# Switch weights folded into the value and output projections of an attention layer

## What was changed

The mean and the scale of the second norm are linear in the token or a factor per token, so the logits can be had without the normalised token. The switch weights are centred (multiplied by I - 1/192) and appended to the output projection and, through it and the value projection, to the values: the projections give eight more columns, which are the unscaled logits. The tokenizer stores the standard deviation beside each token (193 numbers a row), which brings the value columns back to the residual's scale on GpSimd. Second norm rows, transposes and logit matmuls disappear from attention; the expert stage normalises its rows on ScalarE instead of VectorE. Token tiles become 128 and 68 rows in place of twice 98, and the lists of all engines are put in a new order. Residuals get two buffers.

```diff
 # tokenizer
-                act.activation(sd[:, s:s + 1], mv[:, s, 1:2], ACT.Sqrt, bias=eps[:]).then_inc(rooted, 1)
+                act.activation(hs[:, s, D:D + 1], mv[:, s, 1:2], ACT.Sqrt, bias=eps[:]).then_inc(rooted, 1)
...
-            def store_copied(r, s):
-                sp.wait_ge(h_copied, r * RING + (s + 1))
+            def store_rooted(r, s):
+                sp.wait_ge(rooted, r * RING + (s + 1))
                 store(r * RING + s, s)
...
 # attention, SyncE
-            def next_residual(p):
-                sp.wait_ge(xf_turned, p * 2)
-                load_residual(p)
+            def load_residual(p, par):
+                for t, rows in enumerate(CHUNKS):
+                    sp.dma_start(hres[0:rows.stop - rows.start, par, t::2, E:],
+                                 h_dram[rows, bass.ds(p * 2, 2)]).then_inc(res_in[par], 16)
+            def next_residual(p, par):
+                sp.wait_ge(res_added, p * 2 - 2)
+                load_residual(p, par)
...
 # attention, TensorE
-                product(lambda side: bank[0:CHUNKS[side].stop - CHUNKS[side].start, side, 0:H * DV],
+                product(lambda side: bank[0:CHUNKS[side].stop - CHUNKS[side].start, side, 0:H * DV + E],
...
-                for t in range(2):
+                for t, rows in enumerate(CHUNKS):
                     for m in range(NP):
-                        ins = pe.matmul(m_bank[0:HALF, t * D:(t + 1) * D], cc[:, par, m, i, t * HALF:(t + 1) * HALF],
+                        ins = pe.matmul(m_bank[0:rows.stop - rows.start, t * (E + D):(t + 1) * (E + D)], cc[:, par, m, i, rows],
                                         wo[:, m], start=(m == 0), stop=(m == NP - 1))
-            def turn(tail, i):
-                pe.wait_ge(xf_ready, tail * 2 + (i + 1))
...
-                        ins = pe.transpose(m_bank[0:DC, c * N + t * HALF:c * N + (t + 1) * HALF],
-                                           xf[:, i * 2 + t, c * DC:(c + 1) * DC], ident[0:HALF, 0:HALF])
-            def logits(tail):
-                pe.wait_ge(xfT_copied, tail * 2 + 2)
...
+            def fold_switch():
+                for k in range(3):
                     for c in range(ND):
-                        ins = pe.matmul(m_bank[0:HALF, t * E:(t + 1) * E],
-                                        xfT[:, t // 2, c, t % 2 * HALF:(t % 2 + 1) * HALF], sw[:, c],
+                        ins = pe.matmul(m_bank[:, k * E:(k + 1) * E], centre[:, c, k * 128:(k + 1) * 128], sw[:, c],
                                         start=(c == 0), stop=(c == ND - 1))
+                ins.then_inc(centred, 1)
+                pe.wait_ge(centred_kept, 1)
+                for m in range(NP):
+                    pe.matmul(o_bank[:, m * E:(m + 1) * E], woT[:, 0, m * 128:(m + 1) * 128], wv[:, 1, H * DV:],
+                              start=True, stop=False)
...
             def pair(r, par):
                 p = r * 2 + par
                 now, gated, added, routed = live(p), live(p - 1), live(p - 2), live(p - 3)
                 if now:
                     pe.wait_ge(x_in[par], r * 16 + 16)
-                    project(p, par, 0, False)
-                    project(p, par, 1, True)
+                    project(p, par, 0, True)
                 if gated:
                     scores(p - 1, 1 - par, 2, 0)
                 if now:
-                    project(p, par, 2, True)
-                if gated:
-                    scores(p - 1, 1 - par, 2, 1)
+                    project(p, par, 1, False)
                 if added:
                     project_out(p - 2, par, 0)
                 if gated:
+                    scores(p - 1, 1 - par, 2, 1)
+                if now:
+                    project(p, par, 2, False)
+                if gated:
                     outputs(p - 1, 2)
-                if now:
-                    project(p, par, 3, False)
                 if added:
                     project_out(p - 2, par, 1)
                 if now:
+                    project(p, par, 3, True)
                     scores(p, par, 0, 0)
                     if not later(p):
                         pe.wait_ge(weights_in, ALL_IN)
+                        fold_switch()
                     values(p, par, 0, False)
+                if routed:
+                    prefix(p - 3)
                 if gated:
                     group_statistics(p - 1)
-                if routed:
-                    prefix(p - 3)
-                if now:
+                if now:
+                    values(p, par, 1, True)
                     scores(p, par, 0, 1)
-                    values(p, par, 1, False)
-                    gates(p, par, 0, True)
+                    gates(p, par, 0, False)
                     project(p, par, 4, True)
                     scores(p, par, 1, 0)
                     outputs(p, 0)
-                if added:
-                    turn(p - 2, 0)
-                if now:
                     project(p, par, 5, True)
                     scores(p, par, 1, 1)
-                if added:
-                    turn(p - 2, 1)
-                if now:
                     gates(p, par, 1, True)
                     outputs(p, 1)
-                if added:
-                    logits(p - 2)
...
 # attention, ScalarE: copy_xfT and normalize_rows are removed
...
 # attention, GpSimd
+            def scale_logits(r, p, par):
+                pool.wait_ge(v_copied, p * 2 + 2)
+                pool.wait_ge(res_in[par], r * 32 + 32)
+                pool.tensor_tensor(hres[:, par, :, 0:E], v[:, :, :, H * DV:].rearrange("p i t e -> p (i t) e"),
+                                   hres[:, par, :, E + D:].broadcast_to([128, 4, E]), ALU.mult).then_inc(z_scaled, 1)
...
 # attention, VectorE
-                dve.tensor_tensor(row[:, par, at, 0:D], m_bank[0:HALF, 0:2 * D].rearrange("p (t f) -> p t f", t=2),
-                                  hres[:, at], ALU.add).then_inc(res_added, 1)
+                dve.tensor_tensor(row[:, par, at, 0:MEAN], m_bank[:, 0:2 * MEAN].rearrange("p (t f) -> p t f", t=2),
+                                  hres[:, par, at, 0:MEAN], ALU.add).then_inc(res_added, 1)
...
-                dve.wait_ge(z_made, tail + 1)
-                chain.link(dve.tensor_tensor(z[:], m_bank[0:HALF, 0:4 * E].rearrange("p (t e) -> p t e", t=4), swb[:], ALU.add))
+                chain.link(dve.tensor_tensor(z[:], row[:, par, :, 0:E], ny[:, 2 * NP:].unsqueeze(2).broadcast_to(wide), ALU.mult))
+                chain.link(dve.tensor_tensor(z[:], z[:], swb[:], ALU.add))
...
 # experts: normalize moves from VectorE's list to ScalarE's, ahead of each group's gelu
-                    ins = dve.tensor_scalar(xf[:, s, t], rows[:, s, t, 0:D], rows[:, s, t, D:D + 1],
-                                            rows[:, s, t, D + 1:D + 2], ALU.subtract, ALU.mult)
+                    ins = act.activation(xf[:, s, t], rows[:, s, t, 0:D], ACT.Identity, bias=rows[:, s, t, D:D + 1],
+                                         scale=rows[:, s, t, D + 1:D + 2])
...
-    h_dram = nc.dram_tensor("h_rows", (HALF, 2, B, D), F32, kind="Internal").ap()
+    h_dram = nc.dram_tensor("h_rows", (N, B, D + 1), F32, kind="Internal").ap()
```

More of the change, by code:

```diff
@@ L90, in constants @@
     steps[PSTEPS:] = 2.0 ** np.arange(ISTEPS - 1, -1, -1)
-    tid = (np.arange(NT)[None, :] * HALF + np.arange(HALF)[:, None]).astype(f)
+    at = np.arange(NT)
+    here = np.arange(128)[:, None] + at[None, :] % 2 * 128
+    tid = np.where(here < N, at[None, :] // 2 * N + here, EMPTY).astype(f)
+    expert = np.broadcast_to(np.arange(E, dtype=f) / f(E), (128, 4, E)).copy()
+    pick = expert.copy()
+    pick[N - 128:, 1::2] = -1.0
+    centre = (np.eye(D) - 1.0 / D).astype(f)
+    centre = np.concatenate([centre[:, LOW:], centre[:, :128], centre[:, :LOW], centre[:, 128:]], axis=1)
     NK = -(-TOKENS // G)
@@ L100, in constants @@
         "c_halves": np.repeat(np.repeat(np.eye(2, dtype=f), PARTS, axis=0), 64, axis=1),
-        "c_before": np.triu(np.ones((HALF, HALF), f), 1),
-        "c_steps": np.broadcast_to(steps, (HALF, PSTEPS + ISTEPS)).copy(),
+        "c_before": np.triu(np.ones((128, 128), f), 1),
+        "c_steps": np.broadcast_to(steps, (128, PSTEPS + ISTEPS)).copy(),
         "c_tid": tid,
-        "c_region": np.broadcast_to(regs, (HALF, E)).copy(),
-        "c_expert": np.broadcast_to(np.tile(np.arange(E, dtype=f) / f(E), 4), (HALF, 4 * E)).copy(),
+        "c_region": np.broadcast_to(regs, (128, E)).copy(),
+        "c_expert": expert.reshape(128, -1), "c_pick": pick.reshape(128, -1),
+        "c_centre": centre.reshape(ND, DC, 384).transpose(1, 0, 2).reshape(DC, -1).copy(),
         "c_fill": fill,
@@ L370, in count @@
                 dve.wait_ge(h_copied, r * RING + (s + 1))
-                chain.link(dve.bn_stats(st[:, s], hs[:, s]), alone)
+                chain.link(dve.bn_stats(st[:, s], hs[:, s, 0:D]), alone)
                 dve.bn_aggr(mv[:, s], st[:, s]).then_inc(counted, 1)
@@ L537, in attend @@
```

(154 more changed lines are left out.)

233 lines of the change are left out of this document (95 added, 138 removed).

## The program it belongs to

```python
h = tokenize(x, ...)                                   # (64, 196, 192)
h = h + attention(_layernorm(h), ...)                  # 6 heads, xPos, decay mask, group norm, gate, Wo
h = h + ffn(_layernorm(h), switch_w, switch_b, ...)
# in attention
V = (x @ Wv).reshape(B, T, H, DV)
...
return normed * gate @ Wo
# in ffn
probs = softmax(xf @ switch_w + switch_b)              # xf: the normalised tokens
prob_max, routes = max(probs), argmax(probs)           # expert of each token, its weight
...                                                    # each expert takes its 1960 best tokens
y = where(keep, expert(xf), xf)
out = y * prob_max
```

## Where the time went without the edit

| | |
|---|---|
| Time, median of three (lowest to highest) | 2065.08 us (2064.55 to 2068.95) |
| Profiled execution: its time, its span | 2072.44 us, 2069.9 us |
| TensorE matmuls (PE), share of the span | 1931.2 us, 93% |
| VectorE (DVE) | 1472.9 us, 71% |
| GpSimd (POOL) | 1006.5 us, 49% |
| ScalarE (ACT) | 793.1 us, 38% |

### Profiler output for the unedited kernel

How to read it: one execution, slowest core, us unless ns; L and a number is a source line. 1 busy time by engine, 2 the same in 40 slices (tenths; PEclk the granted TensorE clock), 3 DMA queues, 4 the chain that set the end, 5 groups by cost and what they waited for, 6 DMA issues and landing times. The chain is left out here.

```text
span 2069.9 us, 43440 instructions
## 1 busy us (share of the span) xinstructions
PE 1931.2 (93%) x13068; PEld 1358.5 (66%) x13068; DVE 1472.9 (71%) x4267; ACT 793.1 (38%) x1880; POOL 1006.5 (49%) x677
## 2 busy tenths in 40 slices
PE   6889789999999999999999999999739999899997
PEld 3444346666666666666666666666528878788886
DVE  6888736777777777777777778777537777566664
ACT  4666523434334334344343343443312322233332
POOL 0000066667666766766676667667212322334343
PEclk8666689999999999999999999999769999999999
DMA  9999720101001001001010010010055555566662
GB/s 355 373 366 362 250 99 9 35 21 31 29 23 37 20 26 34 20 26 34 20 34 25 24 36 20 26 34 12 28 164 164 189 168 163 178 220 216 212 217 70
DMA packets 133504, 226.06 MB, mean 109 GB/s; under 512 B 33722, under 2 KB 102023, under 8 KB 133262
## 3 DMA queue, kind: packets, MB, share of 16 engines
q1 hardware_dynamic: 118126, 203.09, 28.7%
q0 software_dynamic: 13904, 20.84, 3.1%
q10 hardware_dynamic: 1360, 1.00, 0.2%
HBM read 179.77 MB, written 37.23 MB: 105 GB/s over the span
## 5 line engine op out<-in xcount | busy, mean ns | idle before, releaser
L979 POOL TENSOR_TENSOR att_swapped<-att_swapped,att_sin_t 128x784 f32<-128x784 f32 x192 | 356.1, 1854 | 422.1 <-ACT att_swapped L868 421.5
L984 POOL TENSOR_TENSOR att_rot<-att_rot,att_swapped 128x784 f32<-128x784 f32 x192 | 355.2, 1850 | 68.0 <-DVE att_rot L1029 55.2
L656 PE MATMUL pj<-att_x,att_wqk 128*128 128x392 f32 x768 | 295.4, 514 | 0.0
L1679 ACT ACTIVATE ffn_hid<-ffn_h,ffn_b 128x256 f32<-128x256 f32 x336 | 134.9, 474 | 345.2 <-PE ffn_h L1599 343.9
L1029 DVE TENSOR_TENSOR att_rot<-pj,att_cos_t 128x784 f32<-128x784 f32 x192 | 183.1, 966 | 108.1 <-ACT att_swapped L868 108.1
L1705 POOL DMA_INDIRECT out<-ffn_y,ffn_token x112 | 128.0, 1143 | 269.9 <-DVE ffn_y L1453 245.2
L868 ACT ACTIVATE att_swapped<-pj 128x784 f32<-128x784 f32 x192 | 157.3, 822 | 232.9 <-PE pj L656 123.1
L726 PEld LDWEIGHTS s_bank<-att_rot 64*128 64x128 f32 (+1 forms) x3072 | 206.0, 163 | 58.1 <-issue 10.6
L1612 PE MATMUL ffn_o<-ffn_w,ffn_hid 128*128 128x192 f32 x1344 | 230.9, 329 | 0.0
L726 PE MATMUL s_bank<-att_rot 64*128 64x196 f32 (+1 forms) x3072 | 214.8, 279 | 7.5 <-DVE att_sm L1039 6.4
L990 POOL DMA_INDIRECT dispatched<-att_row,att_slot_i x128 | 123.0, 961 | 199.9 <-DVE att_slot_i L1170 165.6
(11 more groups left out here) (161 smaller groups left out, 2996.4 us busy)
## 6 DMA issues: line engine op xcount, KB each, us to landing
tok_patches<-in_patches SPq DMA_DIRECT2D x98, 768.0 KB, 5.9
ffn_w<-in_w SPq DMA_DIRECT2D x112, 576.0 KB, 4.8
att_x<-xT SPq DMA_DIRECT2D x32, 392.0 KB, 3.1
ffn_rows<-dispatched SPq DMA_DIRECT2D x56, 196.0 KB, 2.8
h_rows<-tok_hs SPq DMA_DIRECT2D x98, 96.0 KB, 5.0
att_hres<-h_rows SPq DMA_DIRECT2D x64, 147.0 KB
ffn_b<-in_b SPq DMA_DIRECT2D x56, 96.0 KB, 5.7
ffn_fix_rows<-dispatched SPq DMA_DIRECT2D x24, 196.0 KB, 2.5
```

The costliest lines, as they stand in the source:

```text
L656: ins = pe.matmul(out(side), lhs(side, slice(0, 128), 1 - side, side), rhs(side, slice(0, 128), 1 - side, side), start=first, stop=not first)
L979: pool.tensor_tensor(swapped[:, n % 2], swapped[:, n % 2], sin_t[:, n % 2].unsqueeze(2).broadcast_to([128, 2, 2, N]), ALU.mult).then_inc(q ...
L984: pool.tensor_tensor(dst, dst, swapped[:, n % 2], ALU.add).then_inc(qk_rotated, 1)
L1679: act.activation(hid[:, s, m], h_out(m), ACT.Gelu, bias=b1[:, s, m:m + 1]).then_inc(h_active, 1)
```

## Forecast, written ahead of the run

The prediction took TensorE to bound attention: 2.15 us a pair over 32 pairs saves 69 us, the drain about 8, and the start adds about 4. It forecast 1992 us from 2065.08, range 1965 to 2025.

## On the chip

Run time went down by 2.7%.

The changed kernel takes 2012.0 us (median of four, 2007.67 to 2014.24) against 2066.56 us (four runs): a ratio of 0.9733, 95% interval 0.9711 to 0.9755, so 54.6 us less where 73 were forecast (1992 from 2065.08). The profiled execution took 2007.67 us, its span is 2005.6 us.

The account below looks back on a forecast made before the run.

Parts of the forecast that it names:

- The work removed from TensorE: Attention loop: logit matmuls and transposes leave TensorE, 2.4 us a pair; net of added columns 2.15, x 32 = 69 us.
- With over 70 us free in 300 none of them should take over: Attention: ScalarE loses work, VectorE and GpSimd gain one small operation each; none of the three should become the bound.
- In the experts TensorE stays the bound; moving the normalisation is neutral: Experts stage: TensorE still bounds it, so normalising rows on ScalarE instead of VectorE changes nothing.
- The drain: Between attention and experts: a shorter chain of normalise, transpose, copy and logits should save about 8 us.
- The start: Kernel start: folding of the weights and its loads add about 4 us.
- The tokenizer's longer rows: DMA-bound tokenizer: rows of 772 instead of 768 bytes may add a few us.
- The way to the other side: 772-byte rows slow the first 280 us by a tenth, attention keeps 37.5 us a pair: about 2090 us; slower 0.04.
- a ring of swaps, rotations and residual loads: Attention loop, in the slower case: this ring holds the loop at its 37.5 us a pair.

## Afterwards

### Why the prediction held for the time and not for its parts

The main cause of the 54.6 us is the work that TensorE lost in attention: put back alone it cost 31 us. About a third is VectorE's relief in the experts: undone alone it cost 18 us. The prediction said faster, 1992 us in a range of 1965 to 2025; it was 2012.0. Two errors of opposite sign stand behind that, and it was luck that they made up for each other: with the normalisation of the experts' rows back on VectorE, which the prediction took to be neutral, the kernel took 2032.63 us, 0.9819 of the kernel before, which is about 2028 us from the 2065.08 of the forecast and outside the range.

**The work removed from TensorE: right.** The prediction reckoned 2.15 us of TensorE's time a pair, 2.4 us removed less some columns that came back, and a little more from the order. With two items moved in VectorE's list a pair takes 35.29 us against 37.72, which is 2.43 us. With eight transposes and eight logit matmuls put back as dead work the kernel took 2045.65 us instead of 2012, and pairs returned to 37.9 to 38.0 us. Less the 0.52 us that TensorE waits in each of these, the removed work is worth 2.15 us a pair, somewhat under the 2.4 forecast; what else changed in TensorE's list made up for it with 0.28 us net of the new columns.

**"With over 70 us free in 300 none of them should take over": the step that failed.** It read room from busy shares. VectorE is busy 227.6 us of 300 after the change, much as before, and still TensorE waited for it: 0.5 us in each pair and 1.40 us more in each second one. VectorE works its list in order, and a free quarter of its time is of no use where the one operation that TensorE needs, the "straightening" that empties a PSUM bank, stands behind others. The new list has four small operations on older logits (2.1 us) ahead of the straightening that frees the first bank, and 3.0 us of weights and row statistics ahead of another; in each of the two places one operation of 0.2 us takes about 1.5 and ends with a multiplication of GpSimd. And at the end of each pass of its loop VectorE stands 3.1 us. So pairs took 36.82 us instead of 35.29, and the loop gave 38.1 us in the traces instead of 69. With the logit shift and the row statistics moved behind the straightenings, and nothing else, the kernel took 1974.95 us, 40 us less: the missing part of the forecast, and a little more, is in these two places.

**"In the experts TensorE stays the bound; moving the normalisation is neutral": wrong, by 18 us.** TensorE was the bound of the stage's late groups only (8.58 us a group before and after). In the first 24 groups VectorE also searches for the experts' limits, a chain of short operations that hands work to TensorE and waits for its sums. Its normalisation of 0.67 us stood in that chain, and TensorE waited 0.5 us for it in three groups of four (11.8 us over 18 waits, one of them 3.4 us long, which stays after the change). When the limits were then fetched, VectorE waited 8.8 us for a DMA with the normalisation of the next rows behind it in its list, and TensorE lost 5.9 us. With the same work on ScalarE both are gone. With the normalisation put back on VectorE alone the kernel took 2032.63 us, and both waits returned. No row that the prediction rests on is from the experts.

**The drain: right.** 8 us forecast, 10.8 in the traces: the chain of normalise, transpose, copy and logits no longer stands between the last pairs. The trace agrees on the place: from the last pair's statistics to TensorE's last matmul of the routing 37.2 us became 26.1, and from there to the experts' first transposes 24.9 us stayed 25.2. **The start: a little short.** 4 us forecast, 6.5 in the traces, where the folding and some 1 MB of further loads stand (6.26 MB moved from 255 to 290 us, 5.27 before). **The tokenizer's longer rows: nothing to be seen.** Attention's first VectorE instruction came at 255.19 us against 255.63. None of these three was tried on its own.

The way to the other side, an attention loop that keeps its 37.5 us, half came true: of the 2.4 us removed, 1.3 to 1.5 went into waits. They were for VectorE's list and not, as the prediction named it, for a ring of swaps, rotations and residual loads; but GpSimd's part of the rotations has a share in them, since VectorE stood over 1 us for it ahead of each of the two straightenings.

### What to carry to other kernels

When the bounding engine loses work, look for the next wait in the orders of the other engines, not in their busy shares: list for each bank it needs what stands ahead of the release, and put work for older items behind it. A small operation on an engine that hands results back and forth with TensorE can cost TensorE most of its length (0.5 of 0.67 us here), and far more where it stands behind a wait (5.9 us), though neither engine's busy share shows it. Read a stage by its repeated unit, here a pair or a group, because a share of 96% hides a wait that comes in each of them.

### What the runs showed that was not expected

VectorE stood 3.1 us at the end of each pass of its loop with no wait that the trace shows (7 times and 22.0 us in 600 us), and half as often, 4 times and 12.9 us, with twice the pairs in a pass; halving their number took 14 us off the whole time, with a list in which TensorE needs VectorE right after them. In the kernel with the two items moved the stand is still there (3.13 us), but TensorE waits there only once in 600 us, for 0.8 us. It is no fixed price of a loop's end: in the kernel before, whose loop on VectorE has two pairs a pass too, VectorE is idle at most 2.0 us ahead of a pair's first operation, and the profile puts that down to ScalarE.

The Trainium skill, in "Runtime: NRT & Kernel Launch", section "Instruction fetch mechanics", says that a taken branch to a place outside the buffered instructions has to fetch them before the engine goes on. The place and the count of the stands would suit that, but no run here shows that fetching is what fills the 3.1 us, and the end of VectorE's loop in the kernel before shows no such stand. The Trainium skill, in "Advanced Engine Details and Errata", section "Control Flow Timing", gives a compare-and-branch about 108 ns, far below the 3.10 us that the trace shows here.

The multiplication of 128x32 logits took 1.44 us right behind the decay, and 0.18 us in the kernel with the two items moved, where it came after the straightening of unit 1; there the third operation behind it took 1.51 us in place of 0.19. The price goes with what GpSimd does at that time and not with the operation: a GpSimd multiplication that had begun earlier ran until 927.81 us in the first kernel and until 628.76 us in the second, and the two long operations ended at 927.85 and 628.82 us. The same holds for all 49 VectorE operations on 128x32 elements that took over 0.9 us between 600 and 1200 us of the changed kernel: each ended 0.04 to 0.08 us after a GpSimd multiplication that had begun before it. So over 1 us of what stands ahead of each of the two straightenings is a stand for GpSimd. No run moved GpSimd's work, so what this costs TensorE, and whether another order of GpSimd's list would have served as well as the two moves, is not shown.
